# Two k-rows of a packed weight get their scale rows from TensorE instead of a gather, and the unpacking moves under a convolution

**Profile.** How to read it: one execution, slowest core, us unless ns; L and a number is a source line. 1 busy time by engine, 2 the same in 40 slices (tenths; PEclk the granted TensorE clock), 3 DMA queues, 4 the chain that set the end, 5 groups by cost and what they waited for, 6 DMA issues and landing times.

```text
span 204.2 us, 3123 instructions; the slowest of 8 cores (197.5 to 204.2 us)
## 1 busy us (share of the span) xinstructions
PE 171.5 (84%) x1234; PEld 129.6 (63%) x1234; DVE 113.6 (56%) x207; ACT 56.2 (28%) x155; POOL 68.6 (34%) x64
## 2 busy tenths in 40 slices
PE   0399999992899956878999809997999999999990
PEld 0378888771657534546959407886687778977630
DVE  2711903469687991154026878697655978344410
ACT  2010023482333244122003445482202234020000
POOL 0650010102321798442605797710003274030200
PEclk9999888999699995899999985988899999999998
DMA  6799999999998206703731259484000000000002
GB/s 134 235 323 320 323 317 323 319 332 304 342 296 312 90 0 101 184 27 96 102 129 43 77 131 231 140 215 96 3 0 3 0 0 3 0 3 0 0 0 106
DMA packets 10514, 28.90 MB, mean 141 GB/s; under 512 B 1602, under 2 KB 4930, under 8 KB 9476
## 3 DMA queue, kind: packets, MB, share of 16 engines
q1 hardware_dynamic: 8756, 18.70, 31.0%
q0 software_dynamic: 1456, 9.73, 17.3%
q10 hardware_dynamic: 288, 0.27, 0.4%
HBM read 26.60 MB, written 2.10 MB: 141 GB/s over the span
## 4 chain that ended last, share of the span: by engine, by line
PE 48%; DMA 20%; SPq 11%; DVE 6%; POOL 6%; ACT 3%; issue 3%; DVEq 0%
DMA w_rest<-w_rest_in 14%; PE ps L1251 12%; PE ps L1258 10%; SPq L295 5%; PE ps L1188 5%; DMA kb<-qk_dram 3%; DMA qk_dram<-qk 3%; POOL qk L918 2%; PE ps L1207 2%; PE ps L1224 2%; PE ps L764 2%; POOL vb L948 2%; PE ps L729 2%; PE ps L752 2%; DVE gu L263 2%
## 5 line engine op out<-in xcount | busy, mean ns | idle before, releaser
L1251 PE MATMUL ps<-xT,gu 128*128 128x256 f32 x176 | 43.6, 408 | 5.7 <-DVE yf L1041 5.7
L1251 PEld LDWEIGHTS ps<-xT,gu 128*128 128x128 f32 x176 | 36.3, 207 | 15.3 <-issue 10.0
L1258 PE MATMUL ps<-d,h 128*128 128x512 f32 x44 | 21.0, 611 | 0.0
L652 PE MATMUL ps<-xT,w_conv 128*128 128x256 f32 x72 | 19.1, 436 | 0.2 <-ACT xT L411 0.2
L652 PEld LDWEIGHTS ps<-xT,w_conv 128*128 128x128 f32 x72 | 15.9, 222 | 3.0 <-ACT xT L411 0.2
L391 ACT ACTIVATE prob<-ps,nmx 128x128 f32<-128x128 f32 x32 | 11.3, 366 | 22.2 <-DVE nmx L558 22.0
L324 POOL DMA_INDIRECT gu<-gu_table,idx x4 | 4.0, 1008 | 39.7 <-DMA w_rest<-w_rest_in 34.7
L1122 DVE SCALAR_TENSOR_TENSOR gs<-th,ps 128x256 f32<-128x256 f32 x11 | 4.6, 419 | 20.4 <-ACT th L1007 20.4
L1188 PE MATMUL ps<-xT,w 128*128 128x128 f32 x128 | 14.8, 276 | 0.6 <-ACT xT L1011 0.6
L1188 PEld LDWEIGHTS ps<-xT,w 128*128 128x128 f32 x128 | 14.4, 192 | 1.1 <-issue 0.6
L263 DVE SCALAR_TENSOR_TENSOR gu<-pk,gu 128x1408 f32<-128x1408 uint8 x8 | 13.6, 1714 | 0.1
(11 more groups left out here) (136 smaller groups left out, 316.8 us busy)
## 6 DMA issues: line engine op xcount, KB each, us to landing
w<-w_in SPq DMA_DIRECT2D x3, 1024.0 KB, 29.2
w_rest<-w_rest_in SPq DMA_DIRECT2D x5, 512.0 KB, 18.7
w_conv<-w_conv_in SPq DMA_DIRECT2D x4, 576.0 KB, 13.0
qk_dram<-qk SPq DMA_DIRECT2D x8, 192.0 KB, 4.1
qb<-qk_dram SPq DMA_DIRECT2D x6, 256.0 KB, 5.2
kb<-qk_dram SPq DMA_DIRECT2D x6, 256.0 KB, 5.5
pk<-gu_packed_in SPq DMA_DIRECT2D x4, 352.0 KB, 17.7
w_rest<-w_rest_in SPq DMA_DIRECT2D x1, 1024.0 KB, 16.2
```

Of the source, the lines that this page charges most:

```text
L652: last = pe.matmul(ps[:, CONV[m], 0:L], w_conv[:, c + m * W:c + (m + 1) * W], xT[:, k, j:j + L], start=first, stop=end)
L1251: last = pe.matmul(ps[:, MM + m % 2, up * L:(up + 1) * L], gu_tile(m, k, up), xT[:, k, :], start=(k == 0), stop=(k == KD - 1))
L1258: last = pe.matmul(ps[:, ACC + t, :], h[:, n % NH, t * P:(t + 1) * P], d[:, n, 0:D], start=(n == 0), stop=(n == FT - 1), skip_group_check= ...
```

**Starting point.**

| what | value |
|---|---|
| time, median of 3 runs | 205.69 us (205.08 to 206.78) |
| the profiled execution | 206.48 us, span 204.2 us on its slowest core (core 2) |
| spans of the other cores | 197.5 to 203.5 us |
| busy: TensorE, VectorE, ScalarE, GpSimd | 171.5, 113.6, 56.2, 68.6 us |
| chain of waits by engine | PE 48%, DMA 20%, SP's queue 11%, DVE 6%, POOL 6%, ACT 3% |
| DMA | 28.90 MB; 296 to 342 GB/s from 10 to 66 us, 90 GB/s or less in the next two slices |
| GpSimd's four gathers of `gu` | 4.0 us busy, 39.7 us idle just before them, 34.7 of it until a part of `w_rest` landed |
| ScalarE, one eviction of 128x256 | 385 ns (L1007) |
| VectorE, one `gu_scaled` half, 128x1408 | 1714 ns (L263) |
| first `gate_up` matmul | 5.7 us idle before it, released by VectorE's `yf` (L1041) |

**Task.**

```python
def _dequant(qw, qz, sc, g_idx):
    """GPTQ v2 dequant: W[i,j] = sc[g[i],j] * (wq[i,j] - (zq[g[i],j] + 1))."""
    ...
    return sc[g_idx] * (wq - zq[g_idx])

w_gu = _dequant(qweight_gu, qzeros_gu, scales_gu, g_idx_gu)      # 512 x 2752
inter = jnp.einsum('bsh,hf->bsf', x, w_gu)
gate, up = (inter[..., :INTER], inter[..., INTER:])
h = jax.nn.silu(gate) * up
w_d = _dequant(qweight_down, qzeros_down, scales_down, g_idx_down)
return jnp.einsum('bsf,fh->bsh', h, w_d)
...
xn = _layernorm(x, axis=-1)
x = x + _L0_attn_ref(xn, ...) + _L0_ffn_ref(xn, ...)
xn = _layernorm(x, axis=-1)
x = x + _L1_attn_ref(xn, ...) + _L1_ffn_ref(xn, ...)
```

**Modification.** For k-rows 0 and 1 the gather fetches only the zeros. Their scale rows are picked on TensorE: VectorE compares the group index of each row with the group number of each of four partitions (`choose`), which gives a 0/1 matrix; a matmul of it with the table of scales (`tab`, 4 rows) gives the scale rows in PSUM, and ScalarE copies them to `gu`. That is done in three groups of columns, two ahead of the transposes of `x`, the third inside the convolution. K-rows 0, 1 and 2 are all unpacked before the attention loop; k-row 3 is unpacked in layer 1, ahead of the `rest(u)` steps. The gather of k-row 2 waits for a part of the convolution's weights only, that of k-row 3 is issued in attention step 1 and waits for no load. In layer 1, `value_rows` moves between the `rest(u)` steps, banks are exchanged, and `gate_up(1)` waits for two of the eight `rest` steps instead of all.

```diff
-    S_PREPARED = {1: 1, 4: 2}
-    S_SCALED = {2: (1, 0), 3: (1, 1), 5: (2, 0), 6: (2, 1)}
-    GATHER_AFTER = {1: rest_in[1], 2: rest_in[4], 3: rest_in[6]}
+    SELECTED = 2
+    GROUPS = ((0, 512), (512, 1024), (1024, GU_COLS // 2))
+    CHOICE = ((XT, XT + 1, XT + 2, XT + 3), (MM, MM + 1, BASE, BASE + 1), (XT, XT + 1, XT + 2, XT + 3))
+    GROUP_AFTER = 2
+    S_GATHER = {1: 3}
...
     def on_sync(sp):
+        sp.dma_start(sh[:], index_in).then_inc(index_loaded, 16)
+        sp.dma_start(xin[0:P, 0, :], x[0:P, :]).then_inc(x_in[0], 16)
+        for r in range(KD):
+            sp.dma_start(tab[P // KD * r:P // KD * r + G_GU, :], gu_table[:, r % 2 * GU_COLS // 2:(r % 2 + 1) * GU_COLS // 2]).then_inc(tab_in, 16)
...
-            if n == 1:
-                packed(0)
+            packed(n - 1)
...
     def on_pool(pool):
         def gather(k):
-            pool.indirect_dma_start(gu[:, k, :], None, gu_table, bass.IndirectOffsetOnAxis(idx[:, k:k + 1], 0)).then_inc(gu_in[k], 16)
+            first, table = (GU_COLS, gu_zeros) if k < SELECTED else (0, gu_table)
+            pool.indirect_dma_start(gu[:, k, first:GU_ROW], None, table, bass.IndirectOffsetOnAxis(idx[:, k:k + 1], 0)).then_inc(gu_in[k], 16)
...
-        gather(0)
+        for k in range(SELECTED):
+            gather(k)
...
-        for k in range(1, KD):
-            if k in GATHER_AFTER:
-                pool.wait_ge(GATHER_AFTER[k], 16)
-            gather(k)
+        pool.wait_ge(conv_in[1], 16)
+        gather(SELECTED)
         for s in range(STEPS):
...
+            if s in S_GATHER:
+                gather(S_GATHER[s])
...
     def on_act(act):
+        def spread_out(n):
+            first, end = GROUPS[n]
+            for r in range(KD):
+                c = r % 2 * GU_COLS // 2
+                act.wait_ge(group_full, KD * n + r + 1)
+                act.activation(gu[:, r // 2, c + first:c + end], ps[:, CHOICE[n][r], 0:end - first], ACT.Copy).then_inc(group_out, 1)
...
+        for n in range(2):
+            spread_out(n)
...
             act.activation(xT[:, k, :], ps[:, XT + k, 0:LC], ACT.Copy).then_inc(xT_act, 1)
+        spread_out(2)
...
     def on_dve(dve):
+        def choose():
+            group, wrapped = (sh[:, n:n + 1].bitcast(F32) for n in (C_GROUP, C_WRAPPED))
...
+            dve.tensor_copy(near[:], ir[:]).then_inc(choice_chain, 1)
+            dve.tensor_scalar(near[:], near[:], float(-G_GU), float(G_GU - 1), ALU.max, ALU.min).then_inc(choice_chain, 1)
+            dve.tensor_scalar(same[:], near[:], group, None, ALU.is_equal).then_inc(choice_chain, 1)
+            dve.scalar_tensor_tensor(chosen[:], near[:], wrapped, same[:], ALU.is_equal, ALU.add).then_inc(choice_chain, 1)
...
+        choose()
         indices()
         norm()
...
+        for k in range(SELECTED):
+            prepared(k)
+        for k in range(SELECTED + 1):
+            if k == SELECTED:
+                prepared(k)
             for half in range(2):
                 gu_scaled(dve, k, half)
...
-            if s in S_PREPARED:
...
-            if s in S_SCALED:
-                gu_scaled(dve, *S_SCALED[s])
...
     def on_pe(pe):
+        def scales_chosen(n):
+            first, end = GROUPS[n]
+            for r in range(KD):
+                own = slice(P // KD * r, P // KD * r + G_GU)
+                pe.matmul(ps[:, CHOICE[n][r], 0:end - first], chosen[own, :], tab[own, first:end], start=True, stop=True).then_inc(group_full, 1)
...
         def convolution():
+                    if j + k == 0:
+                        pe.wait_ge(group_out, 2 * KD)
...
+                    if j * KD + k == GROUP_AFTER:
+                        scales_chosen(2)
...
+        pe.wait_ge(tab_in, 16 * KD)
+        pe.wait_ge(choice_chain, 4)
+        for n in range(2):
+            scales_chosen(n)
         pe.wait_ge(ident_in, 16)
+        pe.wait_ge(group_out, KD)
         transposes_in()
...
 def layer1(...):
-    XT, QK, V = ((OUT, MM + 1), (SC + 1, OUT)), (ACC, ACC + 1, SC, MM + 1), (MM, OUT + 1)
+    XT, QK, V = ((OUT, SC), (SC + 1, OUT)), (MM + 1, ACC, ACC + 1, SC), (MM, OUT + 1)
...
         norm(1)
+        nibbles, turned, split, summed, scaled = keep["gu_steps"]
+        for k in LATE:
+            nibbles(dve, k)
+            turned(dve, k)
+            split(dve, k)
+            summed(dve, k)
+            for half in range(2):
+                scaled(dve, k, half)
+        d_nibbles()
         dve.wait_ge(s_["xt_done1"], 2 * NCH)
         dve.tensor_copy(placed(1, 2), turned_in(1, 2)).then_inc(s_["xT_dve1"], 1)
-        d_nibbles()
...
         for u in range(NQK):
             rest(u)
-            for f, a in between.get(u, ()):
-                f(dve, *a)
-        for c in range(NCH):
-            value_rows(c)
+            if u % 2 and u < 2 * NCH:
+                value_rows(u // 2)
         d_prepared()
...
                 if m == 1:
-                    pe.wait_ge(s_["r_ready"], NQK)
+                    pe.wait_ge(s_["r_ready"], 2)
```

More of the change, by code:

```diff
@@ L89 @@
 N_INDEX = KD + FT
-C_SHIFT, C_LOW, C_ONES, N_CONTROL = N_INDEX, N_INDEX + 1, N_INDEX + 2, N_INDEX + 3
+C_SHIFT, C_LOW, C_ONES, C_GROUP, C_WRAPPED, N_CONTROL = N_INDEX, N_INDEX + 1, N_INDEX + 2, N_INDEX + 3, N_INDEX + 4, N_INDEX + 5
 B_CONV, B_Q, B_K, B_V, B_O, B_Q1, B_K1 = 0, 3, 11, 19, 27, 28, 32
@@ L151, in layer0 @@
 def layer0(nc, ctx, at, ps, x, w_conv_in, w_rest_in, bias_f, proj_b, base_b, ident, ident_bf, causal, iota8,
-           w1_in, gu_packed_in, d_packed_in, gu_table, d_table, index_in, keep):
+           w1_in, gu_packed_in, gu_table, gu_zeros, index_rows, d_packed_in, d_table, index_in, keep):
     x1, idf, w_conv, xin, w1, gu, idx, w1_loaded, w, dpk, sh, bf = (keep[n] for n in "x1 idf w_conv xin w1 gu idx w1_loaded w_rest dpk sh bf".split())
@@ L163, in layer0 @@
     o, brow2, neg = at.row(at.stage + KEYS_AT + 6 * GU_COLS, (("o", [P, NPAIR, L], F32), ("brow2", [P, D], F32), ("neg", [P, HG * P], BF16)))
+    tab, = at.row(at.stage + 4 * (KD * LC + 3 * L + 2 * NPAIR * L), (("tab", [P, GU_COLS // 2], F32),))
+    ir, near, same, chosen = at.row(at.stage + 4 * (KD * LC + 3 * L + 2 * NPAIR * L + 3 * HG * P + 2 * HG * P + NPAIR * L), (
+        ("ir", [P, P], I32), ("near", [P, P], F32), ("same", [P, P], F32), ("chosen", [P, P], F32)))
     idb = sb("idb", [P, P], BF16)
@@ L197, in layer0 @@
     gu_in = [sem(f"gu_in{k}") for k in range(KD)]
+    rows_in, tab_in, choice_chain, group_full, group_out = (sem(n) for n in "rows_in tab_in choice_chain group_full group_out".split())
     zeroed, kh_zeroed, mhalf_set, brow_ready = sem("zeroed"), sem("kh_zeroed"), sem("mhalf_set"), sem("brow_ready")
@@ L220, in layer0 @@
     I_STEPS = 4
-    EARLY = 1
-    S_PREPARED = {1: 1, 4: 2}
-    S_SCALED = {2: (1, 0), 3: (1, 1), 5: (2, 0), 6: (2, 1)}
-    GATHER_AFTER = {1: rest_in[1], 2: rest_in[4], 3: rest_in[6]}
+    SELECTED = 2
[3 more added lines that the diff above has]
+    S_GATHER = {1: 3}
     S_RESIDUAL = 4
@@ L261, in gu_scaled @@
         dve.wait_ge(gu_sum, k + 1)
+        if k < SELECTED:
+            dve.wait_ge(group_out, KD * (len(GROUPS) - 1) + 2 * k + half + 1)
         v = gu[:, k, c]
@@ L277, in packed @@
             sp.dma_start(pk[:, k, :], gu_packed_in[:, k * GU_COLS // 4:(k + 1) * GU_COLS // 4]).then_inc(packed_in[k], 16)
-        for t in (0, 2):
-            sp.dma_start(xin[0:tile_rows(t), t, :], x[t * P:t * P + tile_rows(t), :]).then_inc(x_in[t], 16)
+        sp.dma_start(sh[:], index_in).then_inc(index_loaded, 16)
+        sp.dma_start(xin[0:P, 0, :], x[0:P, :]).then_inc(x_in[0], 16)
+        for r in range(KD):
+            sp.dma_start(tab[P // KD * r:P // KD * r + G_GU, :], gu_table[:, r % 2 * GU_COLS // 2:(r % 2 + 1) * GU_COLS // 2]).then_inc(tab_in, 16)
         sp.dma_start(idf[:], ident).then_inc(ident_in, 16)
@@ L299, in on_sync @@
         rest(3)
-        packed(1)
         rest(4)
-        packed(2)
         rest(5)
@@ L316, in rows @@
         def rows(n):
-            pool.indirect_dma_start(keep["d"][:, n, :], None, d_table, bass.IndirectOffsetOnAxis(idx[:, KD + n:KD + n + 1], 0)).then_inc(keep["d_in"][n], 16)
+            pool.indirect_dma_start(keep["d"][:, n, :], None, d_table, bass.IndirectOffsetOnAxis(idx[:, KD + n:KD + n + 1], 0)).then_inc(keep["d_in"], 16)
         def scaled_back(t):
@@ L401, in outputs @@
                                bias=bias(B_V + 2 * hg + hp)).then_inc(o_ready, 1)
-        act.dma_start(sh[:], index_in).then_inc(index_loaded, 16)
-        act.dma_start(xin[0:tile_rows(1), 1, :], x[P:P + tile_rows(1), :]).then_inc(x_in[1], 16)
+        act.dma_start(ir[:], index_rows).then_inc(rows_in, 16)
+        for t in range(1, NTC):
+            act.dma_start(xin[0:tile_rows(t), t, :], x[t * P:t * P + tile_rows(t), :]).then_inc(x_in[t], 16)
+        for n in range(2):
+            spread_out(n)
         def projected(t):
@@ L472, in norm @@
```

(56 more changed lines are left out.)

**Effect.** Run time went down by 5.7%.

The kernel after the change takes 194.88 us (median of 4 runs, 194.34 to 195.47) against 206.24 us for the kernel before beside it: a ratio of 0.9434, 95% interval 0.9376 to 0.9491. The prediction was 198.0 us.

The account below looks back on a forecast made before the run. Layer 0's loop was taken as bound first by GpSimd's wait for w_rest, later by VectorE's scaling. Earlier normalisation 4, clock 1.3 and scaling 3.5, less layer 1's 1.1, gave near 7.7 us: 198.0 us, range 193.5 to 202.5.

Parts of the forecast that it names:

- GpSimd's wait is worth 6.6 us, less what the start costs: Layer 0 attention loop: first normalisation follows its reciprocal, 6.6 us earlier; about 4 us earlier after the later loop start.
- Two scaling pieces leave the chain, 3.5 us: Layer 0 attention loop: two halves of gu's scaling on VectorE, 1.53 and 2.02 us, leave the chain, gaining 3.5 us.
- a cost at the start: Before and in the convolution: twelve matmuls and eight wide evictions, 1.4 us showing ahead and 1.3 us inside.
- the slower end that the prediction named: Near 209 us if k-row 2's full gather lands late and VectorE holds the loop back 7 us or more; slower: 0.05.
- The start costs 2.7 us: Ahead of layer 0's attention loop: added matmuls and evictions make the loop start 2.7 us later.
- The estimate for the evictions: ScalarE at the start: about 0.6 us per 512-wide eviction, estimated from 385 ns for a 256-wide one.
- Layer 1 gives back 1.1 us: Layer 1: the reload of the keys, which the scores wait for, comes about 1.1 us later.
- The step itself: Layer 1: VectorE's value_rows(1) waits for value matmuls; GpSimd's fifth key-split step starts near 119.1 us instead of 117.76.
- the earlier `gate_up` only moves TensorE's idle time: Layer 1: the earlier gate_up only moves TensorE's idle time ahead of the scores; no separate gain was given.
- The prediction's 7.7 us: Whole kernel: total gain forecast from 4 + 1.3 + 3.5 - 1.1, near 7.7 us, so 198 us.

**Why the prediction was right in the sum and wrong in its parts.**

**The main cause.** The attention loop of layer 0 had two brakes at a time: GpSimd's wait for the last weights of layer 0 ahead of the first normalisation, and VectorE's unpacking of two k-rows between the steps. From the first scores to layer 1 the loop took 53.7 us (median core). With the gather moved alone it took 54.4 us, with the unpacking taken out alone 51.1 us, and in the changed kernel, which is rid of both, 42.8 us; with the unpacking put back into the changed kernel it was 52.2 us and the time 208.81 us, against 194.88 us. So the 10.9 us of the loop are a gain of both together, and hardly of either alone. One corner of the comparison is borrowed: no run takes both out of the kernel before itself, and the changed kernel that stands for it also starts its loop later and loads less.

**"GpSimd's wait is worth 6.6 us, less what the start costs": the size was near, the independence wrong.** The first normalisation does follow its reciprocal at once, and with nothing but the gather moved it came 6.3 us earlier, some 1 us of it because that profile's loop began earlier. That run's layer 1 started only 0.2 us earlier: VectorE prepared k-row 1 ahead of the third step's maxima, which stood at 48.66 us there and at 48.98 us before, and TensorE went on at 51.87 and 51.86 us. The step that failed is to add the wait and the scalings as two terms: they ran side by side, each behind the other. The Trainium skill, page "TensorE: Matmul & The Clock Gate", section "Architectural detail: the array is 16× 32×32, not 1× 128×128", says that ScalarE and VectorE take their queues strictly in order. The trace agrees: the maxima begin with the end of the unpacking, without any wait of their own.

**"Two scaling pieces leave the chain, 3.5 us": far too small.** I counted the two pieces that the chain showed. Put back into the changed kernel, some 12 us of unpacking lengthened the loop by 9.4 us. The chain shows one brake at a time; the preparation of k-row 1 was hidden in it behind GpSimd's wait.

**What freed GpSimd was not the move of the gather.** With the wait put back into the changed kernel the time was 194.87 us: the weights it waits for had landed by 39.4 us, against 49.5 us before. The move costs nothing and, in the changed kernel, brings nothing. What brought the landing forward is that less is loaded: 26.18 MB instead of 28.90 MB, with the 2.7 MB taken from the early part. The new order of the loads does not do it: under that order, but with all k-rows gathered in full, the last of these weights landed at 48.1 to 50.4 us on the eight cores, as in the kernel before (46.5 to 49.5 us), against 39.4 to 42.8 us in the changed kernel.

**What the choice on TensorE does.** The prediction priced it as a cost at the start. With all k-rows gathered again, and the unpacking still under the convolution, the convolution's last quarter waited 8.96 us for its weights (one core; 6.5 to 9.6 us on the others of its die), the first scores came at 50.4 us instead of 43.4 us, and the time was 207.85 us. VectorE ended its third k-row late there too, near 44 us instead of 37 us, and on three of the four cores of that die the first keys follow right behind it. The choice lets three k-rows be loaded and unpacked early without holding up the convolution or the keys; as the change is laid out, the rest is worth nothing without it. That is also the slower end that the prediction named, VectorE holding back the first keys with a time near 209 us: it came about only with the choice taken out, and with the convolution late as well.

**"The start costs 2.7 us": too small.** The convolution starts 5.5 us later (16.7 against 11.2 us) and the first scores come 4.4 us later, or 5.4 and 6.2 us later than in the two other profiles that start as the kernel before does and whose convolution ran at full clock. The estimate for the evictions was good (625 ns for 512 columns against the 0.6 us assumed); missing was the landing of the table, 7.05 us from its issue, with 3.79 us of choice matmuls and the transposes behind it. With the choice left out but the new order of the first loads kept, the convolution started at 12.2 us: some 4.5 us of the 5.5 belong to the choice, 1.0 us to the order.

**"Layer 1 gives back 1.1 us": the wrong sign.** The step itself was right: VectorE does stand at the value rows, and GpSimd's fifth step comes 24.8 us after layer 1's first projection instead of 23.4 us. But the queries go out and come back earlier. SyncE has issued their reloads by 113.5 us and then stores the keys as they come; with layer 1 as before it was busy with those reloads until 116.1 us and stored the keys in a bunch. It then waits 3.0 us for the last store (3.0 to 4.4 us on the eight cores) instead of 5.1 us (4.8 to 5.7 us), issues the reload of the keys some 2 us earlier in layer 1, and TensorE meets the scores without a wait for the keys. With layer 1 alone as before the kernel took 197.09 us: a gain of 2.2 us, half of it ahead of the scores (45.4 against 46.5 us) and half behind them (60.0 against 61.0 us). That the earlier query traffic is what speeds the store is argued from the timeline, not shown by a run of its own. That the earlier `gate_up` only moves TensorE's idle time was right: it waits 7.0 us ahead of the scores now, and 5.7 us for the values and 1.4 us for the keys with layer 1 as before.

**The sum.** By median cores: the start costs 4.4 us at the first scores, the loop gives 10.9 us, layer 1 about 2.8 us; from end to end the median core is 9.1 us shorter (medians of parts do not add exactly). Most of the rest of the 11.4 us is that the slowest core was 3.6 us above the median core before (204.2 against 200.6 us) and is 1.7 us above it now; why the cores draw together was not tested. The prediction's 7.7 us came near by luck, through errors of opposite sign: a start too cheap, and a loop and a layer 1 too poor.

**What to carry to other kernels.**

When two engines are late at the same place, the chain of waits names one of them; take out each alone, and both, before any price is put on one (here both were out only in the changed kernel). Work that an in-order engine does for a later stage belongs where that engine idles, but its inputs must be there too: the bytes it needs early compete with the stage it hides under, and a small table with a matmul can stand in for a gather of copies. A move that undoes a wait may be needless once the loads ahead of it are fewer.

**What the runs showed of the hardware.**

A granted clock that is neither of the two levels: in the profiled execution of the kernel before, all eight cores stood at 0.81 for 5 to 15 us in the convolution (on one die past its end) and again near layer 1's scores. It is in none of the other seven profiles, the kernel before with only the gather moved among them. Windows of 4 us in the convolution, the kernel before, then that one (the clock is the third figure from the end):

```profile
24.00:28.00 4.00, 4.00 (x17) 3.40 (x16) 1.99 (x2) 0.00 (x0) 0.75 (x1) 0.81 0.99 322
```

```profile
24.00:28.00 4.00, 4.00 (x21) 3.49 (x20) 2.71 (x2) 0.00 (x0) 1.53 (x1) 1.00 0.98 312
```

The same 4 us hold 17 matmuls at 0.81 and 21 at 1.00. The Trainium skill, page "TensorE: Matmul & The Clock Gate", Part 1, names a third state of 13/16 for a whole die when three of its cores run dense matmuls, and advises to budget with it for all-core work. Here eight cores ran the same convolution in every profile, and seven of eight never showed it; the measurement decides. In that one profile the first scores come 1.0 and 1.8 us later than in the two others whose lists are the same up to there. It is not what the change gains: that execution took 206.48 us, and the other executions of the kernel before that count, at a mean clock of about 0.95 on the median core against 0.93 in this one, took 204.7 to 207.8 us.

Idle time of TensorE costs twice. In the 7.0 us that it waits in layer 1 the granted clock of the kernel after falls from 1.00 (2.4 GHz) to 0.50 (1.2 GHz), and it is 0.50 in the window from 122 to 126 us and 0.70 in the next; behind the gap at the head of the loop before, it was 0.61 and 0.54 in the two windows of 2 us that followed. That kernel's loop had such a stretch at its head and one near 78 us; the loop of the kernel after has none, and takes 42.8 us on every core.
